# Attention projections at the boundary of two batches: order K, O, Q, V in place of V, O, Q, K, with the sum of squares inside Q

**Profiler page.** How to read it: one execution, slowest core, us unless ns; L and a number is a source line. 1 busy time by engine, 2 the same in 40 slices (tenths; PEclk the granted TensorE clock), 3 DMA queues, 4 the chain that set the end, 5 groups by cost and what they waited for, 6 DMA issues and landing times. The chain is left out here.

```text
span 3156.1 us, 48046 instructions
## 1 busy us (share of the span) xinstructions
PE 2794.0 (89%) x17938; PEld 1352.7 (43%) x17938; DVE 1902.0 (60%) x2575; ACT 1333.7 (42%) x1802; POOL 667.5 (21%) x323
## 2 busy tenths in 40 slices
PE   7789999999993556899989989989988989999989
PEld 4334444444441223344434434534534534444534
DVE  4758678777765235367467466466556656747642
ACT  3233323333323127447436436527526625625621
POOL 0300000000000115225224315305404504403500
PEclk9889999999996666899999999999999999999999
DMA  4544444434446140332332252252252252142222
GB/s 171 163 157 157 132 148 158 143 120 163 147 135 192 51 97 14 89 99 74 114 121 69 93 148 68 88 151 71 81 155 74 68 156 86 61 140 87 71 90 88
DMA packets 181450, 354.30 MB, mean 112 GB/s; under 512 B 46576, under 2 KB 104048, under 8 KB 174960
## 3 DMA queue, kind: packets, MB, share of 16 engines
q1 hardware_dynamic: 181232, 351.41, 35.5%
HBM read 280.05 MB, written 54.53 MB: 106 GB/s over the span
## 5 line engine op out<-in xcount | busy, mean ns | idle before, releaser
L1406 PE MATMUL ps_f<-f_hi,wring 128*128 128x512 f16 x2048 | 679.8, 388 | 31.1 <-DVE f_lo L1864 22.0
L1307 POOL TENSOR_TENSOR split_p<-prob,split_p 128x1024 f16<-128x1024 f32 x256 | 548.1, 2144 | 651.4 <-ACT split_p L1575 651.0
L1780 DVE TENSOR_REDUCE q_max<-ps_s 128x1 f32<-128x512 f32 x512 | 348.4, 684 | 153.3 <-PE ps_s L1414 151.5
L1566 ACT ACTIVATE prob<-ps_t 128x512 f32<-128x512 f32 x512 | 299.1, 592 | 267.6 <-PE ps_t L1430 237.5
L432 PE MATMUL ps_u<-h_hi,up_hi 128*128 128x512 f16 x1024 | 393.0, 384 | 10.5 <-DVE h_lo L646 10.5
L1406 PE MATMUL ps_f<-f_lo,wring 128*128 128x512 f16 x1024 | 397.0, 388 | 0.0
L433 PE MATMUL ps_u<-h_lo,up_hi 128*128 128x512 f16 x1024 | 392.6, 383 | 0.0
L434 PE MATMUL ps_u<-h_hi,up_lo 128*128 128x512 f16 x1024 | 392.2, 383 | 0.0
L1406 PEld LDWEIGHTS ps_f<-f_hi,wring 128*128 128x128 f16 x2048 | 202.6, 99 | 289.8 <-issue 41.9
L585 ACT ACTIVATE gelu<-ps_u 128x512 f32<-128x512 f32 x128 | 76.3, 596 | 563.4 <-PE ps_u L434 563.3
L1406 PE MATMUL ps_f<-g_hi,wring 128*128 128x512 f16 x1024 | 311.3, 378 | 0.0
(11 more groups left out here) (212 smaller groups left out, 4601.9 us busy)
## 6 DMA issues: line engine op xcount, KB each, us to landing
ring<-in_hyper SPq DMA_DIRECT2D x128, 512.0 KB, 4.1
wring<-split_gh SPq DMA_DIRECT2D x128, 512.0 KB, 3.3
wring<-split_attn SPq DMA_DIRECT2D x64, 512.0 KB, 3.7
wring<-split_out SPq DMA_DIRECT2D x64, 512.0 KB, 3.8
qs<-split_p SPq DMA_DIRECT2D x96, 128.0 KB, 4.4
ks<-split_p SPq DMA_DIRECT2D x96, 128.0 KB, 2.8
x_next<-in_x SPq DMA_DIRECT2D x8, 1024.0 KB, 6.7
ring<-in_up SPq DMA_DIRECT2D x16, 512.0 KB, 4.1
```

What stands on the lines that cost most here:

```text
L1307: nc.gpsimd.tensor_tensor(p_lo[:, h % 2, two, :], prob[:, two, :], p_hi[:, h % 2, two, :], ALU.subtract).then_inc(p_lo_done, 1)
L1406: mm = nc.tensor.matmul(ps_f[:, bank, :], lo if term == 2 else hi, r_lo if term == 1 else r_hi, start=(q == 0), stop=(q == count - 1))
L1566: nc.scalar.activation(prob[:, kb, :], ps, ACT.Exp, scale=SCORE_SCALE)\
L1780: nc.vector.tensor_reduce(q_max[:, gp % 2, qb, r:r + 1], ps, AX.X, ALU.max)\
```

**Timings so far.**

- time before, median of 3: 3153.28 us (3151.34 to 3161.24)
- the profiled execution: its time / its span: 3158.08 us / 3156.1 us
- TensorE matmul (PE) busy: 2794.0 us, 89% of the span
- VectorE (DVE) busy: 1902.0 us, 60%
- ScalarE (ACT) busy: 1333.7 us, 42%
- GpSimd (POOL) busy: 667.5 us, 21%
- mean granted TensorE clock: 0.941 of full speed
- share of the 16 DMA engines taken by the main queue: 35.5%

**Reference program.**

```python
def _attention(x, W_q, W_k, W_v, W_o):        # 16 heads of 32
    q, k, v = split(x @ W_q.T), split(x @ W_k.T), split(x @ W_v.T)
    attn = jax.nn.softmax(scale * jnp.einsum('bnqd,bnkd->bnqk', q, k), axis=-1)
    o = jnp.einsum('bnqk,bnkd->bnqd', attn, v)
    return o.transpose(0, 2, 1, 3).reshape(b, l, dm) @ W_o.T
def _swiglu(x, gate_w, hidden_w, out_w, out_b):
    return jax.nn.silu(x @ gate_w.T) * (x @ hidden_w.T) @ out_w.T + out_b
x = x + a_alpha * _attention(_ada_rmsnorm(x, t, attn_gamma_w, attn_beta_w), W_q, W_k, W_v, W_o)
return x + f_alpha * _swiglu(_ada_rmsnorm(x, t, ffn_gamma_w, ffn_beta_w), gate_w, hidden_w, out_w, out_b)
```

**Patch.** The order of the projections at a boundary becomes K, O, Q, V, and that of the first batch Q, K, V. The sum of squares, which stood between Q and K, is issued between the second and the third bank of Q, and the square root behind it moves with it on ScalarE; on VectorE the first half of the reciprocal stands ahead of the last bank of Q, and the scaling of a chunk ahead of V's bank. The DMAs of `stack` for K are queued after the loads of Q's weights, those for Q after the loads of the first feed-forward weights. The work of each instruction is what it was.

```diff
--- before.py
+++ after.py
@@ -951,7 +951,7 @@
         for gp in range(GROUPS - 1):
             if slot == turn_slot(gp):
                 s += [("turn_hi", gp), ("turn_lo", gp)]
-    for i in ("turn", "o") if last else ("v", "turn", "o", "q", "k"):
+    for i in ("turn", "o") if last else ("k", "turn", "o", "q", "v"):
         if i == "turn":
             s += [("turn_hi", GROUPS - 1), ("turn_lo", GROUPS - 1)]
         else:
@@ -961,8 +961,8 @@
 
 
 def first_uses():
-    s = [("prep", k) for k in range(PREP_STEPS)] + [(i, g) for i in "vqk" for g in range(2)]
-    t = [(i, g) for i in "vqk" for g in (2, 3)]
+    s = [("prep", k) for k in range(PREP_STEPS)] + [(i, g) for i in "qkv" for g in range(2)]
+    t = [(i, g) for i in "qkv" for g in (2, 3)]
     return {key: ("s", n) for n, key in enumerate(s)} | {key: ("t", n) for n, key in enumerate(t)}
 
 
@@ -1206,39 +1206,38 @@
                 sp.dma_start(xa[:], dram["y"][0]).then_inc(x1_in, 16)
                 sp.dma_start(raw[:], dram["hyper_out"][:, :, :, 0, :].rearrange("a i p m -> p (a i) m"))\
                     .then_inc(raw_in, 16)
-                load(None, 0, attn_src("v", 0))
-                load(None, 1, attn_src("v", 1))
-                load(None, 2, attn_src("q", 0))
-                load(None, 3, attn_src("q", 1))
+                for i, name in enumerate("qk"):
+                    for half in range(2):
+                        load(None, 2 * i + half, attn_src(name, half))
                 store_residual(0)
-                proj_done(None, "v")
-                load(None, 4, attn_src("k", 0))
-                load(None, 5, attn_src("k", 1))
                 proj_done(None, "q")
-                load(0, 0, attn_src("v", 0))
-                load(0, 1, attn_src("v", 1))
+                load(None, 4, attn_src("v", 0))
+                load(None, 5, attn_src("v", 1))
                 stack(None, 0)
                 proj_done(None, "k")
+                load(0, 0, attn_src("k", 0))
+                load(0, 1, attn_src("k", 1))
+                stack(None, 1)
+                proj_done(None, "v")
                 load(0, 2, attn_src("o", 0))
                 load(0, 3, attn_src("o", 1))
-                stack(None, 1)
 
                 def boundary(b, at):
 
-                    proj_done(b, "v")
+                    proj_done(b, "k")
                     load(b, at + 4, attn_src("q", 0))
                     load(b, at + 5, attn_src("q", 1))
+                    stack(b, 1)
                     proj_done(b, "o")
-                    load(b, at + 6, attn_src("k", 0))
-                    load(b, at + 7, attn_src("k", 1))
+                    load(b, at + 6, attn_src("v", 0))
+                    load(b, at + 7, attn_src("v", 1))
                     proj_done(b, "q")
                     load(b + 1, 0, ffn_src(0))
                     load(b + 1, 1, ffn_src(1))
                     stack(b, 0)
-                    proj_done(b, "k")
+                    proj_done(b, "v")
                     load(b + 1, 2, ffn_src(2))
                     load(b + 1, 3, ffn_src(3))
-                    stack(b, 1)
 
                 load_residual(0)
                 load_next(1)
@@ -1246,7 +1245,7 @@
                 boundary(0, 0)
 
                 def step(b, last):
-                    after = [attn_src(x, i) for x in ("o" if last else "vo") for i in range(2)]
+                    after = [attn_src(x, i) for x in ("o" if last else "ko") for i in range(2)]
                     if not last:
                         load_next(b + 1)
                     for i in range(WRING, UNITS + len(after)):
@@ -1491,24 +1490,25 @@
                 def boundary(b, at, last):
                     if not last:
                         pe.wait_ge(a_done, b + 2)
-                        project(b, "v", at, groups=(0, 1, 2))
+                        project(b, "k", at, groups=(0, 1, 2))
                     turn(b, GROUPS - 1, last)
                     if not last:
-                        project(b, "v", at, groups=(3,))
+                        project(b, "k", at, groups=(3,))
                     for key in ("turn_hi", "turn_lo"):
                         wait_emptied(pe, b, (key, GROUPS - 1), last)
                     project(b, "o", at if last else at + 2, last)
                     if not last:
-                        project(b, "q", at + 4)
+                        project(b, "q", at + 4, groups=(0, 1))
                     sum_squares(b)
                     if not last:
-                        project(b, "k", at + 6)
+                        project(b, "q", at + 4, groups=(2, 3))
+                        project(b, "v", at + 6)
 
                 pe.wait_ge(presets, 2)
                 for k in range(PREP_STEPS):
                     prep(None, 0, k)
                 pe.wait_ge(a_done, 1)
-                for i, name in enumerate("vqk"):
+                for i, name in enumerate("qkv"):
                     project(None, name, 2 * i)
                 pe.wait_ge(pattern_step, 1 + HG)
                 step(0, False)
@@ -1637,7 +1637,7 @@
                 squares(None, 0, 1)
                 root(None, 1)
                 a_high(0)
-                for name in "vqk":
+                for name in "qkv":
                     for gg in range(4):
                         project_high(None, name, gg)
 
@@ -1679,19 +1679,22 @@
                     o_high(b, GROUPS - 1, last)
                     if not last:
                         for gg in range(3):
-                            project_high(b, "v", gg)
+                            project_high(b, "k", gg)
                     turned_high(b, GROUPS - 1, last)
                     if not last:
-                        project_high(b, "v", 3)
+                        project_high(b, "k", 3)
                     for c in range(C):
                         f_squares(b, c, last)
                     if not last:
-                        for gg in range(4):
+                        for gg in range(2):
                             project_high(b, "q", gg)
                     f_root(b)
+                    if not last:
+                        for gg in (2, 3):
+                            project_high(b, "q", gg)
                     for c in range(C):
                         if not last:
-                            project_high(b, "k", c)
+                            project_high(b, "v", c)
                         f_high(b, c)
 
                 step(0, False)
@@ -1761,7 +1764,7 @@
 
                 def project_low(b, name, gg):
                     first = 0 if b is None else 12 * b + 12
-                    order = {"v": 0, "q": 4, "k": 8}[name]
+                    order = 4 * ("qkv" if b is None else "kqv").index(name)
                     dve.wait_ge(proj_hi, first + order + gg + 1)
                     ps = wait_filled(dve, b, (name, gg))
                     if name == "v":
@@ -1982,22 +1985,24 @@
                     o_low(b, GROUPS - 1, last)
                     if not last:
                         for gg in range(3):
-                            project_low(b, "v", gg)
+                            project_low(b, "k", gg)
                     turned_low(b, GROUPS - 1, last)
                     if not last:
-                        project_low(b, "v", 3)
+                        project_low(b, "k", 3)
                     for c in range(C):
                         residual(b, c, last)
                     add_squares(b)
                     if not last:
-                        for gg in range(4):
+                        for gg in range(3):
                             project_low(b, "q", gg)
-                    for half in range(2):
-                        f_inverse(b, half)
+                    f_inverse(b, 0)
+                    if not last:
+                        project_low(b, "q", 3)
+                    f_inverse(b, 1)
                     for c in range(C):
+                        f_scale(b, c)
                         if not last:
-                            project_low(b, "k", c)
-                        f_scale(b, c)
+                            project_low(b, "v", c)
                         if c >= 1:
                             f_low(b, c - 1)
                     f_low(b, C - 1)
```

**Outcome.** New time over old: 0.9824, so faster.

The changed kernel took 3102.25 us (median of 4 runs, 3097.20 to 3106.55) against 3155.09 us (4 runs, 3151.34 to 3161.24): a ratio of 0.9824, 95% interval 0.9813 to 0.9836, faster by 52.8 us. Its profiled execution took 3102.0 us with a span of 3099.9 us, 56.2 us shorter than the profiled span before (3156.1 us); the mean granted clock was 0.944 against 0.941.

What follows compares the result with a forecast made beforehand. TensorE was taken to bound the kernel around the boundaries, idle only behind the last projection. Savings of 25.5 + 10 + 8 + 6 = 49.5 us, less about 2 us of new waits, gave 47 us: 3106 us, range 3086 to 3130 us.

Steps and rivals of the forecast that it cites:

- The wait for K's stack, 25.5 us, taken as gone: First scores wait for K's late stacking DMAs in 7 boundaries; with V last, all 25.5 us were forecast to vanish.
- The wait ahead of step 0, 10 us counted as saved: First scores ahead of step 0 wait 14.3 us for K's stacking; about 4 us stay, 10 are saved.
- The norm's chain, 8 of 15 us: TensorE's f_lo waits in the first feed-forward matmuls: about 15 us in play, 8 counted as saved by the earlier sum.
- New waits, 2 us: Deduction for new waits the change would bring, place not named: about 2 us off the 49.5 us gain.
- The clock, 6 of 12 us: Low clock behind boundary idle time costs about 1.7 us per boundary, 12 us in seven; 6 counted as regained.
- That the terms add up: Gains over the boundaries and step 0 summed: 25.5 + 10 + 8 + 6 = 49.5 us, less about 2.
- The rival named ahead, a DMA contention that would eat the gain: Stacking delays weights or VectorE lags, stalling projections 8 us or more at seven boundaries; about 3165 us; chance of slower 0.03.

**Why the prediction was right in its time, and where its steps were wrong.**

**The main cause.** K's 12 stacking DMAs, which copy K into the layout of the scores, no longer stand at the end of the boundary behind Q's; they run under the projection of O. With everything else of the change in place and only their place in SyncE's queue put back, the kernel took 3169.8 us instead of 3102.25, and TensorE waited 58.2 us for them in seven boundaries. With the new order, but the sum of squares as before and the next batch's loads moved out of the way, it took 3109.6 us, 49 us less than the kernel before. The wait itself was 25.5 us in seven boundaries before and is gone. From the first batch's projection of O to the last batch's the traces are 52.2 us apart: TensorE is idle for 36.1 us less, and it is busy for 16.1 us less with the same matmuls, because the low clock that followed the waits at every boundary before now follows at one of seven.

**The wait for K's stack, 25.5 us, taken as gone: right.** The changed kernel has no such wait. The cover was thinner than reasoned: the last projection's 10 us alone do not hide Q's stacking, whose last DMA landed 2.9 to 4.3 us behind the end of V's projection. The 24 feed-forward matmuls hide the rest, and 3.3 to 5.4 us were left until the first scores in the seven boundaries.

**The wait ahead of step 0, 10 us counted as saved: this step failed.** The wait did fall, from 14.3 to 5.0 us. But with the first batch alone in its old order the kernel took 3102.7 us, ratio 0.9822, where the changed one has 0.9824: the 10 us are not in the time. Where they go is known in part. By the traces of these two kernels 2.3 us go to a longer wait ahead of the adapter's first matmuls (7.8 instead of 5.5 us), and 6.4 us are still there at the first boundary; the kernel with the old first batch then makes up 5.7 us in the seven batches, 5.0 us of them by a better clock. What decides that is open. Against the kernel before, the changed one is only 3.8 us ahead at that boundary, because the waits for the row maxima in step 0 grew from 6.7 to 10.5 us; they are at 10.5 us with the old first batch too, so another part of the change, or chance, brings them.

**The norm's chain, 8 of 15 us: too small.** The profile's waits for f_lo behind projections fell from 15.4 to 8.5 us, but in three boundaries the gap at the loop's head, 6.9 us, has changed its name from "issue" to f_lo. Read by place, TensorE waited for f_lo for 15.4 us before and 1.6 us after: 13.8 us were gained.

**New waits, 2 us: too small as well.** There are 5.3 us of new idle time within the first feed-forward matmuls, in the five boundaries that jump back to the loop's head, and the gap ahead of them grew from 9.1 to 10.1 us in all. The two misses offset each other: the net gain is 7.4 us, where 6 us were forecast.

**The clock, 6 of 12 us: too small, and as large a miss as the one ahead of step 0.** In the 20 us behind the start of the feed-forward matmuls the mean granted clock was 0.74 to 0.91 at all seven boundaries before; after, it was 1.00 at six and 0.91 at one. By these windows about 19 us of clock were in play, 1.8 to 5.2 us a boundary, where the forecast took the 1.7 us of one window for each; and 17 us of them came back, where it took half. Between the two profiled executions TensorE's busy time for the same matmuls fell by 16.1 us. The Trainium skill, "TensorE: Matmul & The Clock Gate", section "What's actually happening", has the engine run at 1.2 GHz after idling and at 2.4 GHz when busy. By that rule, the trace agrees: at full clock the matmuls of 512 columns start 0.216 us apart, in the slow stretches 0.43 us. Yet gaps of 0.8 to 2.3 us stand at all seven boundaries of the changed kernel, and a low stretch follows at one alone.

**That the terms add up: wrong, and the forecast did not see it.** The new order of the projections and the early sum of squares were costed one by one, 35.5 and about 14 us. Alone, the order gave 16 us (3141.0 against 3157.3 us) and the early sum lost 23.5 us (3180.8 us). Together they gave 52.8 us.

- The early sum alone loses because the path to the scores goes through the DMAs: behind Q's last bank come four weight loads and both stacks. From Q's first issue to K's landing it took 24.0 us before, and 26.7 us when K's DMAs start before Q's have landed. A chain that ends sooner only waits longer, and the 1.2 us of the fp32 sum now stand ahead of that stretch. Holding back the 1.5 MB of loads that follow did not help (3180.5 us). Why the two stacks take longer when they overlap is left open.
- The order alone gains little because SyncE, rid of K's stack, issues the 1.5 MB of loads for the batch after at once, right when the engines jump back to the head of the loop. ScalarE then stood idle 5.1 us ahead of the tanh's table load, VectorE's u came late, and TensorE waited for it 16.6 us in five boundaries. With those loads held until the first feed-forward bank was filled, ScalarE's idle time was 2.0 us, the wait for u was down to 0.2 us and the kernel took 3109.6 instead of 3141.0 us; between the batches TensorE was idle for 13.7 us less and, at a better clock, busy for 17.4 us less. In the whole change ScalarE's gap is 3.5 us, and TensorE does not wait for u. Whether holding the loads would gain there too was not run. So most of what the early sum adds to the order can be had by moving two loads instead: 31 of 39 us by the times, 27 of 37 by the ratios to the kernel before (0.9941, 0.9854, 0.9824). What is left, 7 to 10 us, is the early sum itself or what the held loads cost.

That the early loads are the cause of ScalarE's gap is shown by that run; the way in which they are is only argued. In the trace of the order alone, five 8 KB instruction packets of queue 14 started between 2068.4 and 2073.6 us, the first three of them in ScalarE's gap and the first two where the DMA share was 1.04. Five such packets stand at every jump to the loop's head in every trace. The Trainium skill, "DMA: Bandwidth & Descriptors", section "Queues, rings and completion order", says that each DMA engine serves its queue rows in turn by packets, and that row 14 is the runtime's own, for refills and tables among others. That fits instruction packets on a busy engine, but no run here moved them alone.

**The rival named ahead, a DMA contention that would eat the gain: the right resource, the wrong victim.** No projection waited for a weight. With one part of the change alone it is the landing of the second stack, or the engines' start at the loop's head, that comes late while the DMA engines are crowded. In the whole change 5.3 us at the loop's head may be of that kind; no run shows it.

The total came out in part by luck, because two misses offset each other: the 10 us ahead of step 0 are not in the time, and the clock gave 16 us instead of 6. With 25.5 us of K's stack, 7.4 us at the feed-forward matmuls and about 3 us of other waits, the 16 us make the 52.2 us between the batches, where 37.5 us were forecast.

**What to carry to other kernels.**

When the first consumer of a step waits for a rearranging DMA, look for the producer that can be moved ahead of work which needs neither, and move the DMA's place in its queue with it: here that place alone decided 67 us of 3102. Do not add up the gains of moves that meet at one wait; work out for each alone where the path would end, since a chain made shorter in front of a full DMA queue can cost time. And see what a queue that comes free issues next: a load that nobody waits for yet can come in the way of the engines at a loop's head; with the new order alone, to hold it back for some 6 us gave 31 us. Price the clock over all that follows a wait and at every boundary, not in one window: here it was 16 of 52 us. And before you compare two names of a wait between traces, compare the gaps by their place.

**What the runs showed that was not expected.**

- At the head of the loop the engines stood idle without a named wait: ScalarE 2.0 us with the DMA engines calm (share 0.67 and 0.25 in the two windows of 4 us), 2.4 us before, 3.5 us after, 5.1 us with 1.5 MB of loads just issued. Where the boundary ends without that jump there was no gap ahead of ScalarE's table load.
- Two stacks of 12 DMAs of 128 KB, with two weight loads of 512 KB between them, took 24.0 us when the second began 0.8 us behind the first one's landing, and 26.7 us when it began 2.3 us ahead of it. The last DMA then landed 7.8 us behind its issue instead of 1.9 us.
- A wait shorter by 9.3 us at the start of step 0 was worth nothing in the time that the runs can show, though 6.4 us of it still stood in the trace at the first boundary.
- In the same stretch of seven batches TensorE was busy for 1568.7 to 1592.2 us with the same 10460 matmuls, by how often the low clock fell in.
